# Three drive buffers instead of two in a state-space scan, with shifted positions in the order tables

### Which function is being tuned?

```python
xz = einsum('btc,ec->bte', xr, W_in); xc, z = split(xz, 2)
xc = silu(conv4(xc) + conv_b)
dt_in, Bm, Cm = split(einsum('btd,ed->bte', xc, W_xproj), (16, 32))
dt = softplus(einsum('btr,dr->btd', dt_in, W_dt) + b_dt)
dA  = exp(dt * A)              # decay, per state
dBu = (dt * xc) * Bm           # drive, per state
h = dA_t * h + dBu_t           # scan over t
y = sum_over_states(h * C_t) + xc * D_skip
out = rmsnorm((y * silu(z)) @ W_out.T) * ln_w + residual
```

### What was edited?

The drive tile gets three buffers, counted on through the groups; drive w waits for scan w−3 instead of w−2. GpSimd's product gets a wait for its row of C. Two of GpSimd's pairs move (1 to 2, 18 to 17), and some positions move by one to four.

```diff
-XC_PE = (0, 8, 17, 26)
+XC_PE = (0, 10, 17, 26)
-OUT_PE = (5, 13, 21, 29)
-XC_ACT = (4, 13, 22, 30)
-CONV_ACT = (11, 19, 28, 36)
+OUT_PE = (5, 13, 21, 30)
+XC_ACT = (4, 13, 22, 29)
+CONV_ACT = (10, 18, 27, 35)
-RT_ACT = (50, 52)
-ZSILU_ACT = 20
+RT_ACT = (49, 52)
+ZSILU_ACT = 24
-Z_ACT = (41, 43, 57, 62)
-XD_ACT = 45
+Z_ACT = (41, 44, 57, 62)
+XD_ACT = 44
-OUT_DVE = (13, 21, 28, 36)
-U_POOL = (50, 54, 2, 5)
+OUT_DVE = (12, 19, 26, 36)
+U_POOL = (52, 56, 4, 6)
-POOL_PAIRS = (1, 4, 7, 10, 14, 18, 20, 23, 26, 29)
+POOL_PAIRS = (2, 4, 7, 10, 14, 17, 20, 23, 26, 29)
-H_CREDIT = 2
+DRIVES = 3
+H_CREDIT = DRIVES
-        drive = sb("drive", [P, 2, 2, GT])
+        drive = sb("drive", [P, DRIVES, 2, GT])
             def multiply_by_c(n, w):
+                row_there(pool, s_c, n, w)
                 pool.wait_ge(s_h, n * PAIRS + (w + 1 + H_CREDIT))
-                    pool.wait_ge(s_h, n * PAIRS + (w - 1 + H_CREDIT))
-                    nc.gpsimd.tensor_tensor(drive[:, w % 2, :, :], u_sb[:, q, 2 * half:2 * half + 2, :],
+                    pool.wait_ge(s_h, n * PAIRS + (w - DRIVES + 1 + H_CREDIT))
+                    nc.gpsimd.tensor_tensor(drive[:, (n * PAIRS + w) % DRIVES, :, :], u_sb[:, q, 2 * half:2 * half + 2, :],
-                    nc.vector.tensor_tensor_scan(wide(state), wide(decay), wide(drive[:, w % 2, :, :]), 0.0,
+                    nc.vector.tensor_tensor_scan(wide(state), wide(decay), wide(drive[:, (n * PAIRS + w) % DRIVES, :, :]), 0.0,
```

### What did one profiled run look like?

The page is one execution under the profiler, slowest core; times in us unless marked ns, Lnnn a source line. Parts: engine busy times, 40 slices in busy tenths (PEclk is TensorE's granted clock), DMA queues, the critical chain, the costliest instruction groups (busy, mean ns, idle before and its releaser), DMA issues.

```text
span 18534.0 us, 169714 instructions
## 1 busy us (share of the span) xinstructions
PE 12024.9 (65%) x56736; PEld 7980.4 (43%) x56736; DVE 16488.4 (89%) x11489; ACT 11381.5 (61%) x16018; POOL 13560.6 (73%) x6660
## 2 busy tenths in 40 slices
PE   4747747477574775747757477484774747747477
PEld 2534535345353453534535345253552534525345
DVE  8998989989898898988989889898898988989889
ACT  6656666565665656656566565665656656566565
POOL 4958949589495894948849488494884949849498
PEclk7979879798797987979879798797987979879798
DMA  3434424344243442434524345242452424524244
GB/s 90 155 97 144 156 88 154 97 146 156 86 154 97 147 158 85 155 94 148 160 83 155 93 149 160 82 156 92 150 160 83 157 90 151 158 84 157 89 153 149
DMA packets 1365622, 2371.86 MB, mean 128 GB/s; under 512 B 145766, under 2 KB 278758, under 8 KB 1364726
## 3 DMA queue, kind: packets, MB, share of 16 engines
q1 hardware_dynamic: 1364742, 2361.00, 40.0%
HBM read 2284.14 MB, written 76.28 MB: 127 GB/s over the span
## 4 chain that ended last, share of the span: by engine, by line
DVE 41%; POOL 22%; PE 13%; ACT 13%; issue 9%; DMA 1%; DVEq 0%; SPq 0%; POOLq 0%
DVE psum L1134 14%; POOL drive L977 13%; DVE arena L1066 12%; DVE prod L1134 9%; POOL prod L967 5%; ACT psum L895 5%; DVE prod L1146 4%; ACT L740 2%; PE psum L684 2%; PE psum L584 2%; POOL arena L952 2%; POOL xT L993 2%; PE psum L604 2%; PE psum L496 1%; ACT L855 1%
## 5 line engine op out<-in xcount | busy, mean ns | idle before, releaser
L977 POOL TENSOR_TENSOR drive<-arena 128x1024 f32<-128x1024 f32 x4096 | 9620.3, 2360 | 1113.6 <-DVE prod L1134 674.3
L895 ACT ACTIVATE psum<-arena,amat 128x512 f32<-128x512 f32 x8192 | 5314.8, 681 | 4179.1 <-DVE prod L1146 3553.9
L1134 DVE TENSOR_TENSOR_SCAN psum<-psum,drive 128x1024 f32<-128x1024 f32 x2816 | 6445.3, 2289 | 406.9 <-POOL drive L977 292.5
L684 PE MATMUL psum<-ident,prod 128*128 128x128 f32 x32768 | 4683.3, 299 | 1782.0 <-DVE prod L1146 1748.9
L684 PEld LDWEIGHTS psum<-ident,prod 128*128 128x128 f32 x32768 | 4169.5, 156 | 2981.5 <-DVE prod L1146 2342.4
L1146 DVE TENSOR_TENSOR prod<-psum,arena 128x1024 f32<-128x1024 f32 x2816 | 3448.6, 1225 | 367.1 <-DVE psum L1134 6.4
L1134 DVE TENSOR_TENSOR_SCAN prod<-psum,drive 128x1024 f32<-128x1024 f32 x1280 | 2926.4, 2286 | 566.8 <-ACT psum L895 454.1
L967 POOL TENSOR_TENSOR prod<-prod,arena 128x1024 f32<-128x1024 f32 x1280 | 3017.8, 2358 | 0.0
L993 POOL TENSOR_TENSOR xT<-xT,arena 128x512 f32<-128x512 f32 x256 | 314.4, 1272 | 3331.0 <-DVE arena L1079 3331.0
L1066 DVE CUSTOM_DVE_ANT_0 arena<-arena 128x4096 f32<-128x4096 f32 x512 | 2226.3, 4419 | 63.4 <-ACT arena L762 63.4
L584 PE MATMUL psum<-raw,cdiag 128*128 128x512 f32 x3584 | 1984.3, 662 | 436.9 <-ACT raw L812 436.7
(11 more groups left out here) (116 smaller groups left out, 10754.8 us busy)
## 6 DMA issues: line engine op xcount, KB each, us to landing
arena<-bc_rows SPq DMA_DIRECT2D x8192, 256.0 KB, 3.7
arena<-x SPq DMA_DIRECT2D x256, 256.0 KB, 7.3
arena<-x_rows SPq DMA_DIRECT2D x128, 512.0 KB, 4.5
out<-osb SPq DMA_DIRECT2D x256, 256.0 KB, 3.9
bc_rows<-arena SPq DMA_DIRECT2D x128, 64.0 KB, 3.0
x_rows<-arena SPq DMA_DIRECT2D x128, 4.0 KB
win<-win_t SPq DMA_DIRECT2D x1, 1024.0 KB
wout<-wout_t SPq DMA_DIRECT2D x1, 512.0 KB
```

Of the source, the lines that this page charges most:

```text
L684: last = nc.tensor.matmul(ybank[:, kk, m * P:(m + 1) * P], prod[:, w % SLOTS, kk, m * P:(m + 1) * P], ident[:], start=False, stop=(w % NS ...
L895: nc.scalar.activation(hbank[:, w % 2, kk, :], dt_sb[:, q, k, :], ACT.Exp, scale=amat[:, k, s:s + 1]).then_inc(s_da, 1)
L977: nc.gpsimd.tensor_tensor(drive[:, w % 2, :, :], u_sb[:, q, 2 * half:2 * half + 2, :], b_sb[:, w % 4:w % 4 + 1, :].to_broadcast([P, 2, GT] ...
L1134: nc.vector.tensor_tensor_scan(wide(state), wide(decay), wide(drive[:, w % 2, :, :]), 0.0, ALU.mult, ALU.add).then_inc(s_h, 1)
```

### How fast was the old version?

| what | value |
|---|---|
| median of 3 runs | 18537.55 us (18534.05 to 18539.48) |
| profiled execution | 18535.77 us, span 18534.0 us |
| VectorE (DVE) busy | 16488.4 us (89%) |
| GpSimd (POOL) busy | 13560.6 us (73%) |
| TensorE (PE) busy | 12024.9 us (65%) |
| ScalarE (ACT) busy | 11381.5 us (61%) |
| drive on GpSimd, 4096 times | 2360 ns each |
| scan on VectorE, 2816 + 1280 times | 2289 and 2286 ns each |
| product on VectorE, 2816 times | 1225 ns each |
| product on GpSimd, 1280 times | 2358 ns each |

### What was expected?

VectorE was taken to set the pace in the selective scan. Terms: 112 × 0.81 + 128 × 1.5 = 283 us off 18537.55, or 18255, raised to 18270 us for small new waits; range 18110 to 18450 us.

### Did it help?

Change in run time: -3.2%.

The kernel now takes 17950.58 us (17947.8 to 17952.31, 4 runs) against 18537.85 us: a ratio of 0.9683 (95% interval 0.9667 to 0.97), 587 us less. The profiled execution spans 17947.5 us.

The account below looks back on a forecast made before the run.

Parts of the forecast that it names:

- VectorE's own work: In the selective scan: VectorE's own durations stay as they were; no gain counted from them.
- GpSimd's late drives: Before VectorE's scans: a third drive buffer removes nearly all waits, 0.39 and about five times 0.15, some 1.1 us a group.
- The residual's move off the pair in which ScalarE runs the softplus: Residual moves from 50 to 49, taking 0.81 us off the 3.88 us wait at pair 26, in seven of eight groups.
- The silu of z: On ScalarE: moving it from a short GpSimd pair to pair 12, a long one, gains 0.40 us.
- GpSimd's product gives back only the lead: On GpSimd: its product now waits for its scan, only returning the lead to what it was; no loss counted.
- The rival, TensorE held up by its convolution: Second projection ahead of the convolution delays product slots 1 us a group; about 18640 us if GpSimd's part fails; slower: 0.07.

### Why the direction was right and the size wrong

The kernel became 587 us faster. The prediction had seen faster, at 18270 us, but only 268 us of it. The cause is that VectorE, which sets the pace, waits less and starts its next scan earlier (402 us less idle time and 184.5 us less busy time, most of it overlap). Three parts were measured: the third drive buffer added alone to the kernel before took off 222 us (18319.5 us); with the old output places and GpSimd pair 18 put back into the new kernel 163 us returned (18113.4 us); with ScalarE's old places put back 172 us returned (18122.2 us). Together they are 557 of 587. They are of about equal size only when the buffer is counted first, since its worth depends on the order, as the last point tells. The last 30 us were not assigned; GpSimd's pair moved from 1 to 2 was not tried by itself.

The step that failed most is the one on VectorE's own work: the prediction said that its durations stay, and gave the moved output no term, where 163 us came from it. The range ended at 18110 us, 159 us above the measured time.

- **The output's places: left out, the largest fault.** A piece of output (0.46 + 0.42 us) lengthens a pair by 0.83 us where GpSimd has the product, since VectorE goes straight on to the next scan, and by 0.48 us between scan and product of its own pair. Three of four pieces stood at GpSimd's pairs, now none does: 3 × 0.35 = 1.05 us a group. With it went a wait of 0.62 us for ScalarE ahead of pair 20, behind the silu of the next group's convolution. With the old output places and pair 18 put back, that wait returned; with ScalarE's old places it did not. Which of the two, pair or output, ends it was not separated.
- **GpSimd's late drives, put at 1.1 us a group: right mechanism, too small.** The buffer alone took a group (512 tokens, 32 pairs, from scan to scan) from 112.46 to 110.89 us, 1.57. The prediction added up idle time: 0.39 us at one pair and 0.15 at about five. That reading was near: counted over the trace of before, and without the first scan of each image, 760 scans waited for a late drive for 128.5 us, 1.0 us a group. But together they started 194.5 us later than undisturbed ones, 1.5 a group. A scan that follows another without a wait starts 2.20 us after it, though it is 2.28 long; one held up by a late drive loses this overlap as well, and that part is in no idle column. Pairs 3 and 4 alone gained 0.65 us.
- **The residual's move off the pair in which ScalarE runs the softplus, put at 0.81 us: too large.** Over the whole change that pair went from 7.16 to 6.45 us, 0.71, of which 0.18 came with the buffer alone. With all of ScalarE's old places back in the new kernel it takes 6.82 us, 0.37 more; with the old output places the difference is 0.69 (6.98 with the buffer alone, 6.29 with the new ScalarE places, two kernels that differ in u's places and GpSimd's pair 1 as well). A cause that fits, though it was not tried by itself, is ScalarE's wait in this pair for TensorE's matmuls of dt: 183.7 us in the kernel with ScalarE's old places, 230.2 in the new one, 0.42 us more in each of 112 groups, and 0.81 less 0.42 is 0.39. In the two kernels with the old output places it is 185.4 and 195.3, 0.09 a group, and 0.81 less 0.09 is 0.72. These matmuls took 731 ns on the mean in the kernel with ScalarE's old places and 787 in the new one, where 341 of 896 ran at a mean granted clock under 0.75 instead of 211. VectorE still waits 2.2 or 3.3 us there.
- **The silu of z, put at 0.40 us: too small.** The 0.40 was what stuck out behind 0.83 us of output work in the same short pair. With the output elsewhere the same wait is 0.99 us. From pair 9 to pair 11 VectorE took 7.29 us before and, with the third buffer, 7.30 with only the output moved away, 6.59 with only ScalarE's places new and 6.23 with both: the trace showed the rest of a wait that output work hid. At its new place, pair 12, it costs at most little: pairs 12 to 14 take 0.15 us more with ScalarE's new places.
- **GpSimd's product gives back only the lead: right.** It waited 525.6 us in all after the change, and VectorE did not see it: what is left of VectorE's waits for drives, 281.3 us, is 16 waits in the whole kernel, as many as there are images.
- **The rival, TensorE held up by its convolution: did not come.** The convolution's idle time before, 436.9 us, fell to 173.4. The 18640 us given for it does not follow from 1 us a group, which is 112 us (in the groups that have this work) to 128 us on top of 18538.
- **Not foreseen: the moves need the buffer.** All new positions with two buffers took off 159 us only. GpSimd's work on u then made drives late by 1.60 us at pair 29 and 1.78 at pair 5. With this work at its old places two buffers reached 286 us; pair 5 still waited 1.49 us. With three buffers the same choice makes no difference (17942.6 against 17950.6 us). So the buffer is worth 222 us in the old order, and 299 (18241.8 to 17942.6) in the new one with u's old places.

The Trainium skill, page "Perfetto Trace Analysis", section "Optimization Strategy", says that the same gap repeating on the engine that should be saturated can mean that there is no room for the next tile, and names the buffer count. The run with the third buffer alone agrees: the repeated gaps before the scans of pairs 4 and 30 closed, and the kernel took 222 us less. It did not close the gaps at pairs 11, 20 and 26, which belong to ScalarE.

### What carries over to other kernels?

Measure the engine that sets the pace from start to start, stage by stage, and against its own undisturbed interval; idle columns leave out lost overlap, and a wait hidden behind other work shows only its rest. Small extra work of that engine is better placed between two of its dependent instructions, where part of it was free here (0.48 us instead of 0.83), than in the stage that is short because another engine has the product. A deeper buffer and the places of side work are to be tried together: one order cost 141 us with two buffers and nothing with three.

### What did the hardware show?

Back-to-back scans on VectorE start 2.20 us apart though each is 2.28 us long in the trace. A scan that waited for its drive started later than the shown idle time says: in the kernel with the moves alone the scans of pairs 29 and 30 are 596.91 − 594.23 = 2.68 us apart, 0.48 more than 2.20, with 0.39 shown as idle. Over the whole kernel it shows in the run with the third buffer alone: the same instructions on VectorE had 93.6 us less busy time (16488.4 to 16394.8), while the lengths of its scans fell by 18.6 us only (6445.3 to 6431.8 and 2926.4 to 2921.3). The Trainium skill, page "Perfetto Trace Analysis", section "Per-instruction lifecycle: what the profiler-reported window actually captures", says that the reported window runs until the write is acknowledged, while the next instruction may begin to fetch when the first has finished executing; the overlap here agrees with that.

GpSimd's drive took 2360 ns with two buffers and 2366 with three, and VectorE's scan 2289 and 2282: GpSimd's running further ahead beside VectorE slowed neither engine to be seen.

TensorE is not the engine that sets the pace, and yet its granted clock reached VectorE. In the kernel after, four 128x512 matmuls between two steps of ScalarE's softplus took 2.54 us in one group and 3.68 in the next, each time after 3.35 us of idle time on TensorE. The granted clock was 1.00 during that idle time and fell to 0.50, half of 2.4 GHz, behind it: the mean over the four matmuls was 0.75 and 0.54. VectorE waited 2.19 and 3.33 us there.
